# One float32 product replaced by three float32r products of rounded halves, in the first mixing step of an attention and feed-forward kernel

## Chip, cores and metric

The kernel runs on one core of one Trainium2 chip. The metric is the device time of one execution in microseconds (us). The kernel before takes 392.56 us (median of three runs, 390.33 to 393.99).

## What is computed

The input x has 32 samples of 64 channels by 1024 positions. The reference, cut to the parts that matter here:

```
att   = softmax(mlp(cond_128))                       # 32 x 8
agg_w = einsum('bk,koi->boi', att, weight)           # one 64x64 mixing matrix per sample
y     = einsum('boi,bih->boh', agg_w, x) + agg_b     # <- the product that changes
Q, K, V = y * q_bind, y * k_bind, y * v_bind         # 4 heads of 256 positions
x1    = x + (tril * sigmoid(4 * scale * Q K^T)) V
c     = grouped_conv9(x1) + ctx + bias               # 64 channels, 4 groups
out   = x1 + ffn(c)                                  # z = c A^T, 16 of 64 experts gated, B^T
```

The kernel never uses y for V itself; it needs y only for the scores, and V's part is made from x (attention times mixing matrix, times x). So y feeds the scores alone.

## The kernel before

Two samples make a pair (128 partitions), and there are 16 pairs. A pair passes three stages, a (attention), c (convolution) and f (feed-forward). Three pairs are in flight: each step of the program does a of pair n+1, c of pair n and f of pair n-1. The first four steps are written out, twelve run in a loop of two steps a round, two more drain the pipeline. Each engine has its own `step` with its work in a fixed, hand-written order, and semaphores join them; nothing is planned by a cost table. What stands later in an engine's order waits for what stands ahead.

Where float32r is used, an operand is split into a rounded part (`hi`, by ScalarE) and the rest (`lo`, by GpSimd or VectorE), and three products hi*hi, hi*lo and lo*hi are summed in PSUM.

The names around the change:

- `y_product` (L875 to L890, TensorE): eight 128x128 products a pair; stationary is a 128x128 block of x (`x_sb`), moving are the 128 columns of `wt_sb`, the two samples' mixing matrices on its diagonal. Float32.
- `x_high` (L508, ScalarE) and `x_low` (L437, GpSimd): they split x into `x_hi` and `x_lo`, one buffer each, for `attn_x` (L910), the float32r product late in the same step.
- `y_out` (L649, VectorE) adds the bias and writes `yT`; `bind_k` (L426, GpSimd) makes `kT` from it; `scores` (L892) multiplies the two.
- `z_product` (L937) and `out_product` (L974): float32r products with 264 and 512 moving columns; `conv` (L923): float32 with 128.
- In the prologue four products (L872) give the mixing matrices of all samples in two layouts, copied out of PSUM by ScalarE (L502) and VectorE (L621, L641). SP's queue puts those of the first two pairs straight into `wt_sb` and `wn_sb` (L331), all of them into DRAM (L342), and reads them back pair by pair (L289).

TensorE's order within a step, which sets the order of the rest: y_product(a), z_product(f), scores(a), first half of conv(c), m_product(a), turn(f), second half of conv(c), attn_x(a), out_product(f).

Of the kernel before, what the change touches and what calls it, by code (L numbers as in the profile page):

```python
# [28 lines left out]
F32 = mybir.dt.float32  # L29
# [6 lines left out]
P = 128  # L36
# [18 lines left out]
CH = 4  # L55
# [17 lines left out]
def adaln_attn_ffn_kernel(nc, x, pack_p, pack_m, bv, toep, a_t, b_t, out):  # L73
    ctx = ExitStack()
    with ctx:
# [11 lines left out]
        agg_t = nc.dram_tensor("agg_t", (B, S * S), F32, kind="Internal").ap()  # L87
# [32 lines left out]
        vraw = sb("vraw", [P, H, HD])  # L120
# [4 lines left out]
        wt_sb = [sb(f"wt_sb{i}", [P, P]) for i in range(2)]  # L125
# [11 lines left out]
        x_hi = sb("x_hi", [P, H, HD], F32R)  # L137
        x_lo = sb("x_lo", [P, H, HD], F32R)
        r_sb = sb("r_sb", [P, H, HD])
# [15 lines left out]
        agg_sb = [c_sb[:].rearrange("p q m -> p (q m)"), o_sb[:].rearrange("p j c -> p (j c)")]  # L155
# [118 lines left out]
        def _(sp):  # L274
# [7 lines left out]
            def load_weights(pair):  # L282

                n, par = number(pair), pair[1]
                wait(sp, m_mm, n - 1)
                for dst, src, done in ((wt_sb, agg_t, wt_in), (wn_sb, agg_n, wn_in)):
                    for j in range(2):
                        lo, hi = j * S, (j + 1) * S
                        sp.dma_start(dst[par][lo:hi, lo:hi],  # L289
                                     src[bass.ds(n * 2 + j, 1), :].rearrange("a (r c) -> (a r) c", c=S)  # L290
                                     ).then_inc(done[par], 16)
# [34 lines left out]
            for form, dst, done, acts, steps in ((0, wt_sb, wt_in, 4, 9), (1, wn_sb, wn_in, 5, 10)):  # L326
                sp.wait_ge(cond_act, acts)
                sp.wait_ge(cond_dve, steps)
                for b in range(4):
                    par, lo = b // 2, (b % 2) * S  # L330
                    sp.dma_start(dst[par][lo:lo + S, lo:lo + S],  # L331
                                 agg_sb[form][b:P:B, :]).then_inc(done[par], 16)
                if form == 0:
                    sp.wait_ge(bias_out, 16)
                    load_bias((0, 0))
                    load_bias((0, 1))
            sp.dma_start(toep_sb[:], toep).then_inc(toep_in, 16)
            sp.wait_ge(cond_act, 5)
            sp.wait_ge(cond_dve, 10)
            for form, dram in ((0, agg_t), (1, agg_n)):  # L340
                for c in range(CH):
                    sp.dma_start(dram[:, c * CW:(c + 1) * CW],  # L342
                                 agg_sb[form][c * B:(c + 1) * B, :]).then_inc(scratch_out, 16)
            sp.dma_start(b_raw[:], b_t).then_inc(b_in, 16)
            sp.wait_ge(scratch_out, 2 * CH * 16)
# [41 lines left out]
        def _(pool):  # L387
# [26 lines left out]
            for i in range(2):  # L414
                nc.gpsimd.memset(wt_sb[i][:], 0.0)
                last = nc.gpsimd.memset(wn_sb[i][:], 0.0)
# [20 lines left out]
            def x_low(pair):  # L437
                n, par = number(pair), pair[1]
                wait(pool, xhi_rdy, n + 1)
                wait(pool, ax_mm, n * 2)  # L440
                nc.gpsimd.tensor_tensor(x_lo[:], x_sb[par][:], x_hi[:].bitcast(F32),  # L441
# [8 lines left out]

            pool.wait_ge(v_step, 2)
# [9 lines left out]
            def step(a, c, f):  # L461
                if a is not None and not is_second(a):
                    bind_k(a)
                if a is not None:
                    x_low(a)
                if is_first(a):
                    bind_k((0, 1))
# [15 lines left out]
        def _(act):  # L483
# [16 lines left out]
            for form, bank in ((0, ps_z), (1, ps_c)):  # L500
                act.wait_ge(cond_mm, 7 + 2 * form)
                nc.scalar.activation(agg_sb[form][:, 0:512], bank[0][:], ACT.Copy).then_inc(cond_act, 1)  # L502

# [4 lines left out]
            def x_high(pair):  # L508
                n, par = number(pair), pair[1]
                wait(act, x_in[par], pair[0] * 16 + 16)  # L510
                wait(act, ax_mm, n * 2)
                wait(act, xlo_rdy, n)
# [49 lines left out]
            def step(a, c, f):  # L562
                if a is not None:
                    x_high(a)
# [540 lines left out]
```

## Time and profile before

| | |
|---|---|
| median of three runs | 392.56 us |
| profiled execution, its own time | 391.3 us |
| its span, first to last instruction | 389.4 us |
| TensorE matmul records (PE) busy | 361.7 us (93%), 2554 records |
| TensorE weight loads (PEld) busy | 334.7 us (86%) |
| VectorE (DVE) busy | 236.7 us (61%) |
| GpSimd (POOL) busy | 132.5 us (34%) |
| ScalarE (ACT) busy | 90.5 us (23%) |
| mean granted TensorE clock | 0.981 of full |

Matmul records overlap each other, since a next one starts before the one ahead has drained; a record's duration is therefore no measure of what it adds to a chain. The chain of waits is: it counts from end to end. Idle time in brackets behind a row says for what an instruction waited.

### The profile page before, as it was taken

What the parts mean: (1) busy time and instruction counts of PE and PEld (TensorE: products, weight loads), DVE (VectorE), ACT (ScalarE), POOL (GpSimd) and SP (SyncE); (2) the same over time, 40 slices, a digit from 0 to 9 for tenths busy, and PEclk for the clock granted to TensorE, in tenths of its full rate; (3) what the DMA queues carried; (4) which work ended last, traced back from release to release, by engine and by line L of the source; (5) the groups of instructions that cost most, each with busy time, mean ns of one, the idle gap of its engine ahead of it and who ended that gap; (6) DMA issues with size and microseconds to landing.
All of it is one profiled execution on the core that took longest, in us unless ns stands there. A gap on an engine that the chain in (4) does not pass through costs nothing.

```text
span 389.4 us, 7369 instructions
## 1 busy us (share of the span) xinstructions
PE 361.7 (93%) x2554; PEld 334.7 (86%) x2554; DVE 236.7 (61%) x588; ACT 90.5 (23%) x173; POOL 132.5 (34%) x94
## 2 busy tenths in 40 slices
PE   2985695999999999999999999999999999999995
PEld 1474695899898989899999989898989999998984
DVE  1768789638466556657483856655665748374542
ACT  4206421303122221304040212213130404021200
POOL 6556258140422424242414133242424240412010
PEclk9999699699999999999999999999999999999999
DMA  8459232024242515142332424151414233321302
GB/s 295 155 169 312 41 87 43 13 83 90 73 114 67 117 40 134 34 132 38 117 61 76 97 71 112 63 120 40 130 26 138 45 118 55 83 34 57 54 29 81
DMA packets 33886, 35.45 MB, mean 91 GB/s; under 512 B 8336, under 2 KB 26928, under 8 KB 33584
## 3 DMA queue, kind: packets, MB, share of 16 engines
q1 hardware_dynamic: 33824, 34.99, 33.3%
q10 hardware_dynamic: 48, 0.28, 0.2%
q8 instruction: 8, 0.13, 0.1%
q14 instruction: 6, 0.05, 0.0%
HBM read 17.22 MB, written 9.45 MB: 68 GB/s over the span
## 4 chain that ended last, share of the span: by engine, by line
PE 84%; DVE 11%; issue 2%; DMA 1%; ACT 1%; POOL 0%; DVEq 0%; POOLq 0%; ACTq 0%
PE ps_c L932 13%; PE ps_z L983 8%; PE ps_z L987 8%; PE ps_z L982 8%; PE ps_z L950 7%; PE ps_s L899 7%; PE ps_z L951 7%; PE ps_z L963 7%; PE ps_y L887 6%; PE ps_y L918 6%; DVE bm L664 2%; PE ps_s L907 2%; PE ps_t L971 2%; DVE rs L694 1%; DMA pp<-in_pack_p 1%
## 5 line engine op out<-in xcount | busy, mean ns | idle before, releaser
L447 POOL TENSOR_TENSOR c_lo<-c_sb,c_hi 128x1024 fp32r<-128x1024 f32 x16 | 38.4, 2402 | 154.9 <-ACT c_hi L560 154.9
L950 PE MATMUL ps_z<-a_hi,c_hi 128*128 128x264 f32 x240 | 64.1, 299 | 0.3 <-ACT c_hi L560 0.3
L932 PE MATMUL ps_c<-toep_sb,xg 128*128 128x128 f32 x512 | 63.9, 279 | 0.0
L932 PEld LDWEIGHTS ps_c<-toep_sb,xg 128*128 128x128 f32 x512 | 61.4, 196 | 0.0
L951 PE MATMUL ps_z<-a_lo,c_hi 128*128 128x264 f32 x240 | 60.6, 283 | 0.0
L790 DVE TENSOR_TENSOR o_sb<-ps_z,x_sb 128x512 f32<-128x512 f32 x32 | 22.1, 692 | 62.2 <-PE ps_z L987 62.2
L433 POOL TENSOR_TENSOR kT<-yT,qk 128x512 f32<-128x512 f32 x32 | 34.7, 1105 | 73.6 <-DVE yT L656 73.6
L982 PE MATMUL ps_z<-b_hi,zt_hi 128*128 128x512 f32 x128 | 50.5, 394 | 0.8 <-ACT zt_hi L553 0.8
L983 PE MATMUL ps_z<-b_lo,zt_hi 128*128 128x512 f32 x128 | 50.6, 396 | 0.0
L950 PEld LDWEIGHTS ps_z<-a_hi,c_hi 128*128 128x128 f32 x240 | 45.2, 188 | 0.5 <-issue 0.4
L951 PEld LDWEIGHTS ps_z<-a_lo,c_hi 128*128 128x128 f32 x240 | 45.3, 189 | 0.0
L441 POOL TENSOR_TENSOR x_lo<-x_sb,x_hi 128x1024 fp32r<-128x1024 f32 x16 | 38.2, 2390 | 3.0 <-ACT x_hi L513 3.0
L987 PE MATMUL ps_z<-b_hi,zt_lo 128*128 128x512 f32 x128 | 35.0, 395 | 0.0
L963 PE MATMUL ps_z<-a_hi,c_lo 128*128 128x264 f32 x240 | 34.2, 284 | 0.2 <-POOL c_lo L447 0.2
L899 PE MATMUL ps_s<-yT,kT 128*128 128x128 f32 x256 | 32.7, 283 | 1.5 <-POOL kT L433 1.5
L887 PEld LDWEIGHTS ps_y<-wt_sb,x_sb 128*128 128x128 f32 x240 | 30.6, 201 | 2.9 <-issue 1.8
L899 PEld LDWEIGHTS ps_s<-yT,kT 128*128 128x128 f32 x256 | 31.4, 199 | 1.8 <-POOL kT L433 1.8
L520 ACT ACTIVATE q_sb<-ps_z 128x16 f32<-128x16 f32 x15 | 2.8, 184 | 126.4 <-PE ps_z L963 126.4
L675 DVE COPY rs<-ps_t 128x64 f32<-128x64 f32 x16 | 3.6, 224 | 46.0 <-PE ps_t L958 46.0
L963 PEld LDWEIGHTS ps_z<-a_hi,c_lo 128*128 128x128 f32 x240 | 31.1, 188 | 0.4 <-POOL c_lo L447 0.4
L887 PE MATMUL ps_y<-wt_sb,x_sb 128*128 128x128 f32 x240 | 31.0, 285 | 0.2 <-DMA wt_sb<-c_sb 0.2
L982 PEld LDWEIGHTS ps_z<-b_hi,zt_hi 128*128 128x128 f32 x128 | 24.1, 188 | 5.9 <-DVE o_sb L790 1.0
(141 smaller groups left out, 572.6 us busy)
## 6 DMA issues: line engine op xcount, KB each, us to landing
xg<-x_sb SPq DMA_DIRECT2D x128, 64.5 KB, 2.5
x_sb<-in_x SPq DMA_DIRECT2D x16, 512.0 KB, 3.5
out<-o_sb SPq DMA_DIRECT2D x32, 256.0 KB, 2.0
a_raw<-in_a_t SPq DMA_DIRECT2D x1, 2112.0 KB, 11.4
bias_bc<-bias_d SPq DMA_DIRECT2D x16, 128.0 KB, 2.9
b_raw<-in_b_t SPq DMA_DIRECT2D x1, 2048.0 KB, 10.1
vraw<-in_bv SPq DMA_DIRECT2D x1, 512.0 KB, 5.9
toep_sb<-in_toep SPq DMA_DIRECT2D x1, 512.0 KB, 3.9
```

Of the source, the lines that this page charges most:

```text
L433: nc.gpsimd.tensor_tensor(kT[:, tiles], yT[:, tiles], qk[:, tiles].unsqueeze(2).to_broadcast([P, 4, P]), ALU.mult).then_inc(k_rdy, 1)
L441: nc.gpsimd.tensor_tensor(x_lo[:], x_sb[par][:], x_hi[:].bitcast(F32), ALU.subtract).then_inc(xlo_rdy, 1)
L447: nc.gpsimd.tensor_tensor(c_lo[:], c_sb[:], c_hi[:].bitcast(F32), ALU.subtract).then_inc(clo_rdy, 1)
L887: last = nc.tensor.matmul(y_banks(pair)[j][:, k * P:(k + 1) * P], x_sb[par][:, h, half * P:(half + 1) * P], wt_sb[par][:], start=True, sto ...
L899: last = nc.tensor.matmul(ps_s[:, h * P:(h + 1) * P], kT[:, 2 * h + k, :], yT[:, 2 * h + k, :], start=(k == 0), stop=(k == 1))
L932: last = nc.tensor.matmul(ps_c[j][:, g * P:(g + 1) * P], xg[:, j, g, k:k + M], toep_sb[:, g, k, :], start=(k == 0), stop=(k == 1))
L950: nc.tensor.matmul(bank, c_hi[:, q, :], a_hi[:, q, cols], start=(q == 0), stop=False)
L951: nc.tensor.matmul(bank, c_hi[:, q, :], a_lo[:, q, cols], start=False, stop=False)
L963: last = nc.tensor.matmul(bank, c_lo[:, q, :], a_hi[:, q, cols], start=False, stop=(q == Q - 1))
L982: nc.tensor.matmul(ps_z[j][:], zt_hi[:, k, :], b_hi[:, k, cols], start=(k == 0), stop=False)
L983: nc.tensor.matmul(ps_z[j][:], zt_hi[:, k, :], b_lo[:, k, cols], start=False, stop=False)
L987: last = nc.tensor.matmul(ps_z[j][:], zt_lo[:, k, :], b_hi[:, k, cols], start=False, stop=(k == NT - 1))
```

## The change

y is made by float32r products. The mixing matrices are split once, in the prologue, into `agg_th` (rounded, ScalarE copies both halves) and `agg_tl` (the rest, VectorE subtracts). `wt_sb`, its DRAM copy and its loads carry both parts; DMAs of the prologue that handled `agg_t` double in number, those of the steady steps carry two parts each. `x_hi` and `x_lo` become two buffers each, and `y_product` uses them: 16 products with `x_hi` (each block against `wt` hi and `wt` lo), then, behind a wait for `x_lo`, 8 with `x_lo` against `wt` hi. Therefore `x_low` moves ahead of `bind_k` in GpSimd's order, and x of the first two pairs is split in the prologue. `vraw` now shares its buffer with `r_sb`, and the prologue's mixing matrices lie in `c_hi` and `c_lo`.

```diff
...
-        agg_t = nc.dram_tensor("agg_t", (B, S * S), F32, kind="Internal").ap()
+        agg_t = nc.dram_tensor("agg_t", (B, 2, S * S), F32, kind="Internal").ap()
...
-        vraw = sb("vraw", [P, H, HD])
+        r_sb = sb("r_sb", [P, H, HD])
+        vraw = r_sb
...
-        wt_sb = [sb(f"wt_sb{i}", [P, P]) for i in range(2)]
+        wt_sb = [sb(f"wt_sb{i}", [P, 2, P], F32R) for i in range(2)]
...
-        x_hi = sb("x_hi", [P, H, HD], F32R)
-        x_lo = sb("x_lo", [P, H, HD], F32R)
-        r_sb = sb("r_sb", [P, H, HD])
+        x_hi = [sb(f"x_hi{i}", [P, H, HD], F32R) for i in range(2)]
+        x_lo = [sb(f"x_lo{i}", [P, H, HD], F32R) for i in range(2)]
...
-        agg_sb = [c_sb[:].rearrange("p q m -> p (q m)"), o_sb[:].rearrange("p j c -> p (j c)")]
+        agg_th = c_hi[:].rearrange("p q m -> p (q m)")
+        agg_tl = c_lo[:].rearrange("p q m -> p (q m)")
+        agg_n_sb = o_sb[:].rearrange("p j c -> p (j c)")
...
-                for dst, src, done in ((wt_sb, agg_t, wt_in), (wn_sb, agg_n, wn_in)):
-                    for j in range(2):
-                        lo, hi = j * S, (j + 1) * S
-                        sp.dma_start(dst[par][lo:hi, lo:hi],
-                                     src[bass.ds(n * 2 + j, 1), :].rearrange("a (r c) -> (a r) c", c=S)
-                                     ).then_inc(done[par], 16)
+                for j in range(2):
+                    lo, hi = j * S, (j + 1) * S
+                    sp.dma_start(wt_sb[par][lo:hi, :, lo:hi].bitcast(F32),
+                                 agg_t[bass.ds(n * 2 + j, 1), :, :].rearrange("a l (r c) -> (a r) l c", c=S)
+                                 ).then_inc(wt_in[par], 16)
+                for j in range(2):
+                    lo, hi = j * S, (j + 1) * S
+                    sp.dma_start(wn_sb[par][lo:hi, lo:hi],
+                                 agg_n[bass.ds(n * 2 + j, 1), :].rearrange("a (r c) -> (a r) c", c=S)
+                                 ).then_inc(wn_in[par], 16)
...
-            for form, dst, done, acts, steps in ((0, wt_sb, wt_in, 4, 9), (1, wn_sb, wn_in, 5, 10)):
-                sp.wait_ge(cond_act, acts)
-                sp.wait_ge(cond_dve, steps)
-                for b in range(4):
-                    par, lo = b // 2, (b % 2) * S
-                    sp.dma_start(dst[par][lo:lo + S, lo:lo + S],
-                                 agg_sb[form][b:P:B, :]).then_inc(done[par], 16)
-                if form == 0:
-                    sp.wait_ge(bias_out, 16)
-                    load_bias((0, 0))
-                    load_bias((0, 1))
-            sp.dma_start(toep_sb[:], toep).then_inc(toep_in, 16)
             sp.wait_ge(cond_act, 5)
             sp.wait_ge(cond_dve, 10)
-            for form, dram in ((0, agg_t), (1, agg_n)):
-                for c in range(CH):
-                    sp.dma_start(dram[:, c * CW:(c + 1) * CW],
-                                 agg_sb[form][c * B:(c + 1) * B, :]).then_inc(scratch_out, 16)
+            for b in range(4):
+                par, lo = b // 2, (b % 2) * S
+                for part, agg in ((0, agg_th), (1, agg_tl)):
+                    sp.dma_start(wt_sb[par][lo:lo + S, part, lo:lo + S].bitcast(F32),
+                                 agg[b:P:B, :].bitcast(F32)).then_inc(wt_in[par], 16)
+            sp.wait_ge(bias_out, 16)
+            load_bias((0, 0))
+            load_bias((0, 1))
+            sp.wait_ge(cond_act, 6)
+            sp.wait_ge(cond_dve, 11)
+            for b in range(4):
+                par, lo = b // 2, (b % 2) * S
+                sp.dma_start(wn_sb[par][lo:lo + S, lo:lo + S], agg_n_sb[b:P:B, :]).then_inc(wn_in[par], 16)
+            sp.dma_start(toep_sb[:], toep).then_inc(toep_in, 16)
+            for c in range(CH):
+                rows, cols = slice(c * B, (c + 1) * B), slice(c * CW, (c + 1) * CW)
+                for part, agg in ((0, agg_th), (1, agg_tl)):
+                    sp.dma_start(agg_t[:, part, cols], agg[rows, :].bitcast(F32)).then_inc(scratch_out, 16)
+                sp.dma_start(agg_n[:, cols], agg_n_sb[rows, :]).then_inc(scratch_out, 16)
             sp.dma_start(b_raw[:], b_t).then_inc(b_in, 16)
-            sp.wait_ge(scratch_out, 2 * CH * 16)
+            sp.wait_ge(scratch_out, 3 * CH * 16)
...
             def x_low(pair):
                 n, par = number(pair), pair[1]
                 wait(pool, xhi_rdy, n + 1)
-                wait(pool, ax_mm, n * 2)
-                nc.gpsimd.tensor_tensor(x_lo[:], x_sb[par][:], x_hi[:].bitcast(F32),
+                wait(pool, ax_mm, n * 2 - 2)
+                nc.gpsimd.tensor_tensor(x_lo[par][:], x_sb[par][:], x_hi[par][:].bitcast(F32),
                                         ALU.subtract).then_inc(xlo_rdy, 1)
...
+            x_low((0, 0))
...
             def step(a, c, f):
+                if a is not None and not is_first(a) and not is_second(a):
+                    x_low(a)
                 if a is not None and not is_second(a):
                     bind_k(a)
-                if a is not None:
-                    x_low(a)
                 if is_first(a):
+                    x_low((0, 1))
                     bind_k((0, 1))
...
             def x_high(pair):
                 n, par = number(pair), pair[1]
                 wait(act, x_in[par], pair[0] * 16 + 16)
-                wait(act, ax_mm, n * 2)
-                wait(act, xlo_rdy, n)
-                nc.scalar.activation(x_hi[:], x_sb[par][:], ACT.Copy).then_inc(xhi_rdy, 1)
+                wait(act, ax_mm, n * 2 - 2)
+                nc.scalar.activation(x_hi[par][:], x_sb[par][:], ACT.Copy).then_inc(xhi_rdy, 1)
+
+            x_high((0, 0))
+            for j in range(2):
+                act.wait_ge(cond_mm, 7 + j)
+                nc.scalar.activation(agg_th[:, j * 512:(j + 1) * 512], ps_z[j][:], ACT.Copy).then_inc(cond_act, 1)
+            act.wait_ge(cond_mm, 9)
+            nc.scalar.activation(agg_n_sb[:, 0:512], ps_c[0][:], ACT.Copy).then_inc(cond_act, 1)
+            x_high((0, 1))
...
-            dve.wait_ge(cond_mm, 8)
-            nc.vector.tensor_copy(agg_sb[0][:, 512:CW], ps_z[1][:]).then_inc(cond_dve, 1)
+            for j in range(2):
+                dve.wait_ge(cond_act, 4 + j)
+                cols = slice(j * 512, (j + 1) * 512)
+                nc.vector.tensor_tensor(agg_tl[:, cols], ps_z[j][:], agg_th[:, cols].bitcast(F32),
+                                        ALU.subtract).then_inc(cond_dve, 1)
...
             def y_product(pair):
                 n, par = number(pair), pair[1]
-                wait(pe, x_in[par], pair[0] * 16 + 16)
-                wait(pe, wt_in[par], pair[0] * 32 + 32)
+                wait(pe, xhi_rdy, n + 1)
+                wait(pe, wt_in[par], pair[0] * 32 + 64)
+                if not is_second(pair):
+                    wait(pe, r_rdy, n * 4)
+                else:
+                    pe.wait_ge(cond_dve, 10)
+                    pe.wait_ge(cond_act, 5)
                 for j in range(2):
-                    if not is_second(pair):
-                        wait(pe, r_rdy, n * 4 - 2 + 2 * j)
-                    else:
-                        pe.wait_ge(cond_dve, 9)
-                        pe.wait_ge(cond_act, 4)
+                    for k in range(4):
+                        h, half = 2 * j + k // 2, k % 2
+                        for part in range(2):
+                            nc.tensor.matmul(y_banks(pair)[j][:, k * P:(k + 1) * P],
+                                             x_hi[par][:, h, half * P:(half + 1) * P], wt_sb[par][:, part, :],
+                                             start=(k == 0 and part == 0), stop=False)
+                wait(pe, xlo_rdy, n + 1)
+                for j in range(2):
                     for k in range(4):
                         h, half = 2 * j + k // 2, k % 2
                         last = nc.tensor.matmul(y_banks(pair)[j][:, k * P:(k + 1) * P],
-                                                x_sb[par][:, h, half * P:(half + 1) * P],
-                                                wt_sb[par][:], start=True, stop=True)
+                                                x_lo[par][:, h, half * P:(half + 1) * P], wt_sb[par][:, 0, :],
+                                                start=False, stop=(k == 3))
                     last.then_inc(y_mm, 1)
...
-                wait(pe, xlo_rdy, n + 1)
+                par = pair[1]
                 wait(pe, m_rdy, n * 2 + 2)
                 for h in range(H):
-                    for i, (w, m) in enumerate(((m_hi, x_hi), (m_hi, x_lo), (m_lo, x_hi))):
+                    for i, (w, m) in enumerate(((m_hi, x_hi[par]), (m_hi, x_lo[par]), (m_lo, x_hi[par]))):
...
```

TensorE, in the loop: the end of one step's out_product and the start of the next step, where `y_product` stands. Before:

```order
L987 MATMUL ps_z<-b_hi,zt_lo 128x512 x4
L263 UNCONDITIONAL_BRANCH
L263 ISA
L232 ISA x2
L887 MATMUL ps_y<-wt_sb,x_sb 128x128 x8
L232 ISA x2
L950 MATMUL ps_z<-a_hi,c_hi 128x264
```

And after the change:

```order
L1012 MATMUL ps_z<-b_hi,zt_lo 128x512 x4
L265 UNCONDITIONAL_BRANCH
L265 ISA
L234 ISA
L234 REGISTER_ALU
L905 MATMUL ps_y<-wt_sb,x_hi 128x128 x16
L912 MATMUL ps_y<-wt_sb,x_lo 128x128 x8
L234 ISA x2
L975 MATMUL ps_z<-a_hi,c_hi 128x264
```

Eight float32 products have become twenty-four float32r products, at the same place.

GpSimd, one step of the loop (`kT` is `bind_k`, `x_lo` is `x_low`, `c_lo` is the convolution's low part). Before:

```order
L433 TENSOR_TENSOR kT<-yT,qk 128x512
L232 REGISTER_ALU
L433 TENSOR_TENSOR kT<-yT,qk 128x512
L232 REGISTER_ALU
L441 TENSOR_TENSOR x_lo<-x_sb,x_hi 128x1024
L232 ISA
L447 TENSOR_TENSOR c_lo<-c_sb,c_hi 128x1024
```

And after:

```order
L450 TENSOR_TENSOR x_lo<-x_sb,x_hi 128x1024
L234 REGISTER_ALU
L442 TENSOR_TENSOR kT<-yT,qk 128x512
L234 REGISTER_ALU
L442 TENSOR_TENSOR kT<-yT,qk 128x512
L234 ISA
L456 TENSOR_TENSOR c_lo<-c_sb,c_hi 128x1024
```

`x_lo` now stands right behind the `c_lo` of the step before, ahead of both `kT`.

## Rows read from the trace of the kernel before

**Rows 1.** Stretches: us; PE, PEld, DVE, ACT, POOL busy (instructions); PEclk, DMA share, GB/s
```profile
80.00:100.00 20.00, 20.00 (x153) 19.05 (x152) 12.46 (x35) 4.83 (x10) 6.79 (x4) 1.00 0.36 91
...
40.00:60.00 20.00, 17.22 (x123) 16.70 (x124) 15.25 (x25) 7.10 (x8) 8.42 (x5) 0.83 0.29 65
```

**Rows 2.** Chain that ended last, 150 to 172 us: start, us, what
```profile
156.41 0.43 PE ps_s L907 x2
...
159.07 1.43 PE ps_y L918 x12
...
165.15 0.94 PE ps_z L987 x4
166.09 1.78 PE ps_y L887 x16
```

**Rows 3.** Line L887 from 76 us on: count, duration, first and last start
```profile
L887 PE MATMUL ps_y<-wt_sb,x_sb x208: 272/275/275, 81.2 to 337.0; 128*128 128x128 f32 x104
```

**Rows 4.** Weight loads in order of time, 150.5 to 151.5 us
```profile
150.65 0.31 PEld L958 LDWEIGHTS ps_t<-pp,qT_sb 128*128 128x128 f32 x2
150.88 0.19 PEld L950 LDWEIGHTS ps_z<-a_hi,c_hi 128*128 128x128 f32 x1
150.99 0.19 PEld L951 LDWEIGHTS ps_z<-a_lo,c_hi 128*128 128x128 f32 x1
```

**Rows 5.** Groups by line and shape, matmuls (PE) and weight loads (PEld)
```profile
L958 PE MATMUL ps_t<-pp,qT_sb 128*128 128x64 f32 x32 | 5.2, 245 | 0.0
...
L932 PEld LDWEIGHTS ps_c<-toep_sb,xg 128*128 128x128 f32 x512 | 61.4, 196 | 0.0
...
L963 PEld LDWEIGHTS ps_z<-a_hi,c_lo 128*128 128x128 f32 x240 | 31.1, 188 | 0.4 <-POOL c_lo L447 0.4
```

**Rows 6.** In order of time, 158 to 172 us: ScalarE, GpSimd and VectorE
```profile
160.90 1.05 ACT L513 ACTIVATE x_hi<-x_sb 128x1024 fp32r<-128x1024 f32 x1
...
161.07 2.40 POOL L447 TENSOR_TENSOR c_lo<-c_sb,c_hi 128x1024 fp32r<-128x1024 f32 x1 [9.07 <-ACT c_hi L560]
...
163.42 0.69 DVE L790 TENSOR_TENSOR o_sb<-ps_z,x_sb 128x512 f32<-128x512 f32 x1 [1.85 <-PE ps_z L987]
...
166.73 1.29 DVE L782 TENSOR_TENSOR x_sb<-r_sb,x_sb 128x512 f32<-128x512 f32 x2
...
168.70 2.04 POOL L433 TENSOR_TENSOR kT<-yT,qk 128x512 f32<-128x512 f32 x2 [5.22 <-DVE yT L656]
170.69 2.39 POOL L441 TENSOR_TENSOR x_lo<-x_sb,x_hi 128x1024 fp32r<-128x1024 f32 x1
```

**Rows 7.** SP's queue in order of time, 163 to 177 us: DMA issues
```profile
167.64 1.24 SPq L289 DMA_DIRECT2D wt_sb<-agg_t  x2
```

**Rows 8.** Start-up in order of time, 12 to 24 us
```profile
14.48 0.69 DVE L621 COPY c_sb<-ps_z 128x512 f32<-128x512 f32 x1 [0.91 <-PE ps_z L872]
...
15.27 2.42 SPq L331 DMA_DIRECT2D wt_sb<-c_sb  x4
...
16.18 0.60 ACT L502 ACTIVATE o_sb<-ps_c 128x512 f32<-128x512 f32 x1 [2.81 <-PE ps_c L872]
...
18.09 3.75 PE L887 MATMUL ps_y<-wt_sb,x_sb 128*128 128x128 f32 x16 [0.24 <-DMA wt_sb<-c_sb]
```

**Rows 9.** Start-up in order of time, 28 to 63 us
```profile
29.89 3.73 ACT L506 ACTIVATE a_hi<-a_raw 128x4224 fp32r<-128x4224 f32 x1
...
34.64 2.44 POOL L441 TENSOR_TENSOR x_lo<-x_sb,x_hi 128x1024 fp32r<-128x1024 f32 x1 [2.97 <-ACT x_hi L513]
34.79 6.96 DVE L664 TENSOR_TENSOR bm<-mask_ts,bias_bc 64x64 f32<-64x64 f32 x2
37.04 4.63 POOL L470 TENSOR_TENSOR a_lo<-a_raw,a_hi 128x2112 fp32r<-128x2112 f32 x1
...
42.36 1.19 PE L907 MATMUL ps_s<-attnT,wn_sb 128*128 128x256 f32 x2 [6.85 <-DVE attnT L723]
...
55.65 4.09 POOL L433 TENSOR_TENSOR kT<-yT,qk 128x512 f32<-128x512 f32 x2 [0.26 <-DVE yT L656]
```

More of the change, by code:

```diff
@@ L414, in _ @@
             for i in range(2):
-                nc.gpsimd.memset(wt_sb[i][:], 0.0)
+                nc.gpsimd.memset(wt_sb[i][:].bitcast(F32), 0.0)
                 last = nc.gpsimd.memset(wn_sb[i][:], 0.0)
@@ L498, in _ @@
                                  ACT.Abs).then_inc(v_abs, 1)
-            for form, bank in ((0, ps_z), (1, ps_c)):
-                act.wait_ge(cond_mm, 7 + 2 * form)
-                nc.scalar.activation(agg_sb[form][:, 0:512], bank[0][:], ACT.Copy).then_inc(cond_act, 1)
             def weights_high(loaded, raw, high):
@@ L562, in step @@
             def step(a, c, f):
-                if a is not None:
+                if a is not None and not is_first(a) and not is_second(a):
                     x_high(a)
@@ L640, in _ @@
             dve.wait_ge(cond_mm, 10)
-            nc.vector.tensor_copy(agg_sb[1][:, 512:CW], ps_c[1][:]).then_inc(cond_dve, 1)
+            nc.vector.tensor_copy(agg_n_sb[:, 512:CW], ps_c[1][:]).then_inc(cond_dve, 1)
             def split_a():
@@ L832, in step @@
                     split_a()
-                    dve.wait_ge(scratch_out, 2 * CH * 16)
-                    dve.wait_ge(wt_in[1], 32)
+                    dve.wait_ge(scratch_out, 3 * CH * 16)
+                    dve.wait_ge(wt_in[1], 64)
                     dve.wait_ge(wn_in[1], 32)
```

## The prediction

> **What bounds the kernel.** I read the busy times by stretch first, to see where an engine is never idle. From 80 us on TensorE is busy in all of its 20 us, at the full granted clock; the start-up (40 to 60 us: 17.22 busy, clock 0.83) has holes [rows 1]. Then the chain of waits through one step: it stays on TensorE from piece to piece, y_product included, and nothing else stands between [rows 2]. So in the steady part each us that y_product gains or loses is a us of the step; in the start-up a hole may swallow it. From 76 us on y_product has 208 matmul records, 16 a pair, so 13 of the 16 pairs are in the steady part and three in the start-up [rows 3].
>
> **What y_product costs now.** The chain gives 1.78 us for its 16 records, 0.111 us each, so one float32 product of 128 columns costs 0.223 us [rows 2].
>
> **What it will cost.** 24 float32r products with 128 moving columns. The trace has none: its float32r products have 256 to 512 columns. The chain prices those: attn_x 1.43/12 = 0.119 us with 256 columns, out_product 0.94/4 = 0.235 with 512 [rows 2]. The line through both is 0.45 ns a column (0.116/256) plus 0.003 us, which would give 0.061 us at 128 columns, if streaming columns were all that counts. It is not all: each record has a weight load of 128 columns. L958 shows what happens when the columns are few. It is a float32 product of 64 columns, two records [rows 5]. A float32 record streams at 0.43/2 = 0.215 us for 256 columns [rows 2], so 64 would take 0.054. Yet its two loads start at 150.65 and 150.77 (150.65 + 0.31 less one load's 0.19), and the next at 150.88 and 150.99 [rows 4]. They come 0.11 us apart although the columns of L958 need half of that. I read this as a floor under every product that loads 128 columns of weights. The last of those starts is a float32r load behind a float32r load, and it comes 0.11 us after it too [rows 4]. Float32r loads last 188 ns, float32 ones 196 [rows 5], so the format does not make a load cheaper.
>
> So the bounds of one new product are 0.061 us (columns only) below and 0.223 us (it runs as a float32 product does, two records' worth) above. I take 0.111, the float32 record's value, since L958 shows the same floor at half the columns. Then y_product takes 24 x 0.111 = 2.67 us, 0.89 more than 1.78, and 13 steady pairs add **11.6 us**. The count of products is what hurts: rounding halves the passes of a product, and three products in place of one need 24 weight loads where 16 did.
>
> The Trainium skill ("TensorE: Matmul & The Clock Gate", Weight-path perf modes) says that fast weight loading is on for 128 weights whose type is not FP32. If float32r counted as such, the floor would fall and the price would go towards the lower bound; the equal 188 and 196 ns above speak against it. The same page (Back-to-back issue gap) has about 81 ns for a stream of load and matmul pairs with 128 columns; by that, y_product would take 1.94 us, and an estimate of the whole would be near 395 us.
>
> **The splits.** x_high and x_low are the same instructions as before; only their place moves. In ScalarE's order x_hi stays where it was, behind c_hi, and its 1.05 us end at 161.95, 4 us before y_product at 165.93 [rows 2, 6]. On GpSimd x_lo (2.39 us) moves from behind both kT to right behind c_lo (2.40 us from 161.07): it ends near 165.9, and the first product that needs it is the 17th, at 165.93 + 16 x 0.111 = 167.7 [rows 6]. 1.8 us are left: cost nothing. If this cover goes, TensorE waits in y_product, with z_product queued behind. kT stands behind x_lo in GpSimd's order, but it waits for y anyway, 5.22 us before [rows 6]. The first half of y is now done only 0.4 us ahead of the second instead of 0.9, since the x_lo products of both halves come last; y_out and kT move back with it, and scores, which needs them, stands behind the whole of z_product: nothing.
>
> **Moved waits.** y_product waits for all of r_rdy, not half; VectorE writes the last of r in attn_out, ahead of the final at 163.42, and y starts at 165.9 [rows 6]: nothing. The second x buffers drop waits that bind nobody.
>
> **DMAs.** The steady loads of wt stay two a pair, with twice the bytes (64 rows of two 256-byte pieces). Their issue took 1.24 us for two [rows 7]; if the double pieces doubled it, SP's regrouping of x1 would start 1.2 us later, but it gets 0.89 us from the longer y_product. Taken as nothing, at most +0.3 us a step, 4 us in all.
>
> **Start-up.** ScalarE copies both halves of the transposed matrices; the second is ready at 14.48, so rounded at 15.1 (0.60), and VectorE's subtraction (0.69) ends at 15.8 instead of 15.2; four DMAs instead of two, at 2.42/4 = 0.6 each, stand before the first y_product: together 1.8 us [rows 8]. That first y_product runs at the low clock: 3.75 us for 16 records, so some 1.7 more for 24 [rows 8]. These 3.5 us then meet a hole: VectorE's `bm`, two operations, took 6.96 us, since GpSimd was in x_lo (to 37.04) and then a_lo (37.04 + 4.63 = 41.67), and TensorE waited 6.85 for what follows [rows 9]. In the new order x_lo of that pair is already done, and a_lo can start when a_hi is done (29.89 + 3.73 = 33.6, plus 3.5 = 37.1), the same time as before. So most of the 3.5 us vanishes there. What comes back is residual, which may now stand behind a_lo as well (its 1.29 us [rows 6]). I take **+1.5 us** for the start-up, all three of its y_products included, and bound it by -1 (hole shortened) and +5 (all of it paid, residual too).
>
> **Sum.** The profiled execution took 391.3 us, 1.3 below the median of 392.56. 391.3 + 11.6 + 1.5 = 404.4; half of the 1.3 added, as an ordinary run of the new kernel should lie between: **405 us**.
>
> **Rivals.**
>
> 1. *Columns are all that counts* (14 in 100). Each product takes 0.061 us, y_product 1.46, 0.32 less than now: 13 x 0.32 = 4.2 gained, 0.5 left of the start-up, 387.6 us: faster. This is the case on the other side; it decides where the floor of a float32r load is under 0.074 us (24 x 0.074 = 1.78). For it: the straight line through 256 and 512 columns, with next to nothing left over. Against: L958. By the Trainium skill ("FP8 and Floating Point Precision", TensorE Precision Notes) true FP32 takes four passes through the array, and reduced precision is a mode of its own; by passes alone three products of one pass replace four. The trace agrees on the passes, two a record: 0.215 us against 0.119 at 256 columns [rows 2].
> 2. *A float32r product with few columns runs at the float32 rate* (13 in 100). 24 x 0.223 = 5.34 us, 3.56 more, 46.3 in the steady part, and some 6 in the start-up: 444 us. For it: the trace holds no float32r product under 256 columns, so nothing excludes it. Against: nothing in the line through 256 and 512 hints at a second regime.
> 3. *x_lo comes late* (5 in 100). GpSimd's two kT took 4.09 us in the start-up [rows 9] and 2.04 in the steady part [rows 6], so another engine can hold them up by 2.05. If x_lo were held up so, by attn_out or final on VectorE, the margin of 1.8 would be exceeded by 0.3 in each step: +4, 409 us. Against: c_lo starts beside attn_out and takes 2.40, no more than x_lo at its old place [rows 6].
>
> My forecast has 65 in 100, 3 are for something else.
>
> **Numbers.** The forecast's own range, with its start-up and DMA bounds, is 401 to 412 (start-up -2.5 and +3.5 from my value, DMAs +4, a floor of 0.109 or 0.119 in place of 0.111 less than 1 down and 2.5 up, not all at once). An intermediate floor (0.08 to 0.1 us) would reach down to 394, and rival 3 lies inside. 394 to 412 leaves out rival 2 and the better part of rival 1. A measurement here tells about 1% from no change. Faster by over 1% (under 388.6): 0.10, rival 1 mostly. Within 1% (to 396.5): 0.08, its rest and a floor near 0.08. Slower: 0.82.
>
> **What would show it.** Right: in the chain of the new kernel the 16 and 8 products of y_product take 1.8 and 0.9 us, starts 0.11 apart, TensorE still never idle after 80 us, a step of 22.1 us where it had 21.2 ((337.0 - 81.2 - 1.7)/12 [rows 3]). Starts 0.06 apart are rival 1, 0.22 rival 2. A wait at the 17th product for GpSimd's x_lo is rival 3. In the start-up the first y_product should start near 20 us, and m_product of the second pair at 42 to 45 us. I am wrong also if the longer start-up lowers the clock for longer than before.

## The result

The changed kernel takes 406.91 us (median of four runs, 405.8 to 407.81) against 393.27 us for the kernel before, measured alike: a ratio of 1.0359, 95% interval 1.0292 to 1.0425. It is slower; 405 had been forecast. A later set on one chip gave 406.49 and 1.0376 (1.0346 to 1.0407). The profiled execution took 407.77 us with a span of 406.0 us, 16.6 us more than the 389.4 of before.

The page of the changed kernel, busy us by engine:

```profile
span 406.0 us, 7630 instructions
...
PE 380.9 (94%) x2682; PEld 353.6 (87%) x2682; DVE 233.1 (57%) x589; ACT 91.1 (22%) x174; POOL 132.9 (33%) x94
```

128 more matmul records and as many more weight loads, 8 a pair; the other engines' busy time moved by under 4 us each. The stretches, with the columns of [rows 1]:

```profile
40.00:60.00 20.00, 13.60 (x99) 12.82 (x99) 15.00 (x21) 7.95 (x8) 7.37 (x3) 0.99 0.29 65
...
80.00:100.00 20.00, 20.00 (x149) 18.82 (x149) 11.00 (x32) 4.38 (x10) 6.80 (x4) 1.00 0.37 92
...
320.00:340.00 20.00, 20.00 (x151) 18.92 (x149) 11.38 (x32) 4.20 (x9) 6.80 (x4) 1.00 0.33 89
```

From 80 to 380 us, where the pipeline drains, TensorE is still never idle and at the full granted clock, so the steady part is priced by its chain. The chain of waits through one y_product, answering [rows 2]:

```profile
172.58 0.23 PE ps_z L1007
172.81 0.24 PE ps_z L1008
...
173.51 0.93 PE ps_z L1012 x4
174.44 1.73 PE ps_y L905 x16
176.17 0.89 PE ps_y L912 x8
177.07 0.18 PE ps_z L975
```

y_product takes 1.73 + 0.89 = 2.62 us where it took 1.78. All records of its two lines from 76 us on, answering [rows 3]:

```profile
L905 PE MATMUL ps_y<-wt_sb,x_hi x208: 222/274/277, 85.9 to 352.7; 128*128 128x128 f32 x104
...
L912 PE MATMUL ps_y<-wt_sb,x_lo x104: 273/274/275, 87.6 to 353.6; 128*128 128x128 f32 x104
```

Again 13 pairs in the steady part. The last y_product begins 15 records of 0.11 us ahead of 352.7, so twelve steps take 351.0 - 85.9 = 265.1, 22.09 us each, against 21.18 before: 0.91 more a step (0.84 of it inside y_product, the rest at the first product behind it). Twelve steps are 10.9 us, and the last y_product 0.85 more. What remains of the 16.6 lies in the start-up: the first steady y_product begins at 85.88 us, where it was 81.21. That is 4.7 us, three times what had been forecast. So in the two profiled executions the steady part made 11.8 of 16.6 us, the start-up 4.8. These two lie further apart than the medians, which differ by 13.6 us and by 14.4 in the later set. If the steady part's 11.8 holds there too, an estimate of what an ordinary execution loses in the start-up is 1.8 to 2.6 us.

### The profile page after: what moved, and what is told of

The parts are those of the page before. It is cut to its first block, busy times and chain, and to the rows that moved or that the text cites. A ratio compares the mean times of both kernels' runs of the same rounds, so it can differ in the third digit from the quotient of the medians.

```text
span 406.0 us, 7630 instructions
## 1 busy us (share of the span) xinstructions
PE 380.9 (94%) x2682; PEld 353.6 (87%) x2682; DVE 233.1 (57%) x589; ACT 91.1 (22%) x174; POOL 132.9 (33%) x94
## 4 chain that ended last, share of the span: by engine, by line
PE 86%; issue 4%; DVE 3%; POOL 3%; ACT 2%; DMA 2%; SPq 0%; DVEq 0%; POOLq 0%; ACTq 0%
PE ps_c L957 12%; PE ps_z L975 8%; PE ps_z L1008 7%; PE ps_z L1007 7%; PE ps_z L1012 7%; PE ps_z L976 7%; PE ps_z L988 7%; PE ps_s L924 7%; PE ps_y L905 6%; PE ps_y L943 5%; PE ps_y L912 4%; PE ps_s L932 2%; PE ps_t L996 2%; POOL a_lo L481 1%; DMA pp<-in_pack_p 1%
## 5 line engine op out<-in xcount | busy, mean ns | idle before, releaser
L957 PE MATMUL ps_c<-toep_sb,xg 128*128 128x128 f32 x512 | 62.3, 275 | 0.0
L976 PE MATMUL ps_z<-a_lo,c_hi 128*128 128x264 f32 x240 | 61.7, 287 | 0.0
L957 PEld LDWEIGHTS ps_c<-toep_sb,xg 128*128 128x128 f32 x512 | 59.7, 192 | 0.0
L975 PEld LDWEIGHTS ps_z<-a_hi,c_hi 128*128 128x128 f32 x240 | 46.1, 192 | 0.0
L905 PEld LDWEIGHTS ps_y<-wt_sb,x_hi 128*128 128x128 f32 x240 | 31.0, 203 | 7.8 <-issue 3.5
L905 PE MATMUL ps_y<-wt_sb,x_hi 128*128 128x128 f32 x240 | 30.8, 284 | 5.0 <-ACT x_hi L519 3.0
L924 PE MATMUL ps_s<-yT,kT 128*128 128x128 f32 x256 | 34.0, 290 | 1.2 <-POOL kT L442 1.2
L924 PEld LDWEIGHTS ps_s<-yT,kT 128*128 128x128 f32 x256 | 32.7, 206 | 1.4 <-POOL kT L442 1.4
```

The costliest lines, as they stand in the source:

```text
L905: nc.tensor.matmul(y_banks(pair)[j][:, k * P:(k + 1) * P], x_hi[par][:, h, half * P:(half + 1) * P], wt_sb[par][:, part, :], start=(k == 0 ...
L924: last = nc.tensor.matmul(ps_s[:, h * P:(h + 1) * P], kT[:, 2 * h + k, :], yT[:, 2 * h + k, :], start=(k == 0), stop=(k == 1))
L957: last = nc.tensor.matmul(ps_c[j][:, g * P:(g + 1) * P], xg[:, j, g, k:k + M], toep_sb[:, g, k, :], start=(k == 0), stop=(k == 1))
L975: nc.tensor.matmul(bank, c_hi[:, q, :], a_hi[:, q, cols], start=(q == 0), stop=False)
L976: nc.tensor.matmul(bank, c_hi[:, q, :], a_lo[:, q, cols], start=False, stop=False)
```

## Experiments

The theory to test was that a product's pace is set by loading its 128 columns of weights, 0.11 us, so that 24 records cost half as much again as 16. The rival: a float32r product with few moving columns is streamed at two passes a column, which at 128 columns gives nearly the same 0.107 us. The trace of before could not tell these apart, nor could the changed kernel's own. Three kernels each leave a part of `y_product` out to tell them apart; what they compute for y is therefore incomplete.

**y16: the number of records.** The 8 products with x_lo are left out.

```diff
-                            nc.tensor.matmul(y_banks(pair)[j][:, k * P:(k + 1) * P],
...
-                                             start=(k == 0 and part == 0), stop=False)
-                wait(pe, xlo_rdy, n + 1)
...
+                            last = nc.tensor.matmul(y_banks(pair)[j][:, k * P:(k + 1) * P],
...
+                                                    start=(k == 0 and part == 0), stop=(k == 3 and part == 1))
```

> The changed kernel without the 8 products with x_lo in y_product (y then lacks the term x_lo * wt_hi); splits, order and waits stay, the wait for x_lo moves to attn_x. Theory (each record that loads 128 columns of weights costs 0.11 us): y_product falls from 2.62 us to 16 x 0.11 = 1.75, the step from 22.1 to 21.2 us, 13 x 0.87 = 11.3 us less, and the start-up loses the x_lo wait and 8 cold records, 1 to 3 us: 392 to 395 us. Rival (products with few columns share something, so the last 8 are nearly free, or cost more than a third): the step changes by something other than 0.9 us.

Measured 391.01 us, ratio to before 1.0000 (0.9981 to 1.0019), 15 us under the changed kernel. In its chain, attn_x (L937, as long as before) and `y_product`:

```profile
161.49 1.44 PE ps_y L937 x12
...
168.50 1.73 PE ps_y L905 x16
```

The first and last steady y_product of y16, in order of time:

```profile
83.51 1.90 PE L905 MATMUL ps_y<-wt_sb,x_hi 128*128 128x128 f32 x16
...
337.99 1.90 PE L905 MATMUL ps_y<-wt_sb,x_hi 128*128 128x128 f32 x16
```

The step is (337.99 - 83.51)/12 = 21.21 us, that of the kernel before. Sixteen float32r records with 128 columns cost what sixteen float32 records cost; only their number matters. The time is 1 us under the range I had given. The step, which tells theory from rival, is 0.9 us shorter, as expected.

**cols64: half the moving columns.** 64 of 128 moving columns in all pairs but the first two.

```diff
+                w = P if isinstance(pair[0], int) and number(pair) < 2 else S
...
+                            nc.tensor.matmul(y_banks(pair)[j][:, k * P:k * P + w],
+                                             x_hi[par][:, h, half * P:(half + 1) * P], wt_sb[par][:, part, 0:w],
```

> The changed kernel with 64 in place of 128 moving columns in the 24 products of y_product of all pairs but the first two (half of the columns of y are then left out). Theory (weight load sets the pace): starts stay 0.11 us apart, y_product 2.6 us, time as after, 406 to 408. Rival (columns set the pace, a float32r product under 256 columns being streamed at two passes a column, 0.107 us at 128): starts 0.055 apart, y_product 1.35, 13 x 1.27 = 16 us less, 390.

Measured 407.09 us, ratio 1.0418 (1.0379 to 1.0457): no gain at all from half the columns. Its chain:

```profile
172.89 1.71 PE ps_y L906 x16
174.60 0.89 PE ps_y L913 x8
```

0.107 to 0.111 us a record, as with 128 columns. So the moving columns do not set the pace, at one pass or at two.

**wts64: half the stationary columns.** The same edit on the other operand, with 128 moving columns kept.

```diff
+                            nc.tensor.matmul(y_banks(pair)[j][0:w, k * P:(k + 1) * P],
+                                             x_hi[par][:, h, half * P:half * P + w], wt_sb[par][:, part, :],
```

> The changed kernel with 64 in place of 128 stationary columns in the 24 products of y_product of all pairs but the first two (half of the rows of y are left out), 128 moving columns as before. Theory (weight load): starts 0.055 to 0.065 us apart, y_product 1.3 to 1.6 us, 13 to 17 us less, 390 to 394. Rival (two passes a column): starts stay 0.107, 406 to 408. A third (a fixed cost of each record, whatever its size): both this and the run with 64 moving columns stay at 407.

Measured 390.42 us, ratio 0.9977 (0.995 to 1.0003). Its chain:

```profile
169.91 0.96 PE ps_y L906 x16
170.87 0.48 PE ps_y L913 x8
```

A record now costs 0.060 us, and y_product 1.44. With cols64 this shows that the stationary columns, the weights to be loaded, set the pace at 128 by 128: a fixed cost per record would have kept both runs at 407. The 0.060 also bounds the streaming of 128 float32r columns from above, so two passes a column (0.107) are refuted outright; the line through 256 and 512 columns had given 0.061. Which of the two, a load of 64 columns or the streaming of 128, sets the 0.060 itself these runs do not show. The weight loads of the two runs, by line and shape (the last number of each is the mean duration in ns):

```profile
L906 PEld LDWEIGHTS ps_y<-wt_sb,x_hi 128*64 128x64 f32 x224 | 15.5, 135 | 4.9 <-ACT x_hi L519 3.2
```

```profile
L906 PEld LDWEIGHTS ps_y<-wt_sb,x_hi 128*128 128x128 f32 x240 | 32.2, 210 | 7.8 <-issue 3.5 <-ACT x_hi L519 3.2
```

The first is wts64, the second cols64.

The Trainium skill ("TensorE: Matmul & The Clock Gate", LDWEIGHTS) has a load last its columns over 1.2 GHz, by which an estimate is 107 ns for 128 columns and 53 for 64. The 0.108 to 0.111 us from one record to the next agrees with the first and 0.060 is a little over the second; the duration in a load's own row does not, with 210 and 135 ns on average, and there the measurement decides. By the Trainium skill ("TensorE: Matmul & The Clock Gate", Weight-path perf modes) loads of 128 weights in types other than FP32 were measured about twice as fast. Here float32r shows no such thing: 0.108 to 0.111 us a record, against 0.111 for float32.

**moves: everything but the arithmetic.** The kernel before, y still float32 from x_sb, with the double buffers, the early splits and x_low ahead of bind_k.

```diff
...
+                if a is not None and not is_first(a) and not is_second(a):
+                    x_low(a)
                 if a is not None and not is_second(a):
                     bind_k(a)
-                if a is not None:
-                    x_low(a)
...
```

> The kernel before, y still one float32 product from x_sb, with the rest of the change that is no arithmetic: x_hi and x_lo double-buffered, x_low ahead of bind_k, both first pairs split in the prologue, vraw in r_sb's buffer. Theory (these moves are free in the steady part): step 21.2 us as before; start-up: a_lo starts when a_hi is done, 3.4 us sooner, so the hole at 35 to 42 us shrinks, 389 to 394 us. Rival (the moves themselves cost, VectorE and GpSimd holding each other up at new places): step over 21.4, 396 us or more.

Measured 390.08 us, ratio 0.996 (0.9934 to 0.9985). Its steady y_products begin at 81.12 and, the last, at 335.33 us: 21.18 us a step. So the new places of the splits cost nothing in the steady part, and nothing, net, in the start-up either (81.12 against 81.21). The hole (TensorE's idle time) ahead of the second pair's m_product shrank from 6.85 to 4.80 us, though m_product itself came at 42.37, no earlier than the 42.36 of before: VectorE's residual stood behind a_lo in its place (5.74 us where it took 1.30), and the products ahead of the hole came some 2 us later. The whole loss of the changed kernel is therefore in its 24 products and in what they wait for in the start-up.

**ahead: the third y_product's wait.** In the changed kernel's start-up the third y_product stands in wait, first for x_hi, then for x_lo. In order of time:

```profile
54.84 1.28 DVE L757 TENSOR_TENSOR c_sb<-ps_c,bias_bc 128x512 f32<-128x512 f32 x2
...
56.15 1.06 ACT L574 ACTIVATE c_hi<-c_sb 128x1024 fp32r<-128x1024 f32 x1 [3.33 <-DVE c_sb L757]
...
57.12 1.04 ACT L519 ACTIVATE x_hi<-x_sb 128x1024 fp32r<-128x1024 f32 x1
57.29 2.37 POOL L456 TENSOR_TENSOR c_lo<-c_sb,c_hi 128x1024 fp32r<-128x1024 f32 x1 [11.74 <-ACT c_hi L574]
...
58.21 2.52 PE L905 MATMUL ps_y<-wt_sb,x_hi 128*128 128x128 f32 x16 [2.97 <-ACT x_hi L519]
...
59.61 2.35 POOL L450 TENSOR_TENSOR x_lo<-x_sb,x_hi 128x1024 fp32r<-128x1024 f32 x1
...
62.01 1.97 PE L912 MATMUL ps_y<-wt_sb,x_lo 128*128 128x128 f32 x8 [1.29 <-POOL x_lo L450]
```

x_hi stands behind c_hi, c_hi behind the first convolution's eviction, and in this one step the convolution is the last thing TensorE does ahead of y_product; there is no out_product between them yet. In the kernel before y_product needed only x and covered this wait: it began right behind the convolution.

```profile
50.85 1.95 PE L887 MATMUL ps_y<-wt_sb,x_sb 128*128 128x128 f32 x16
53.06 0.36 PE L950 MATMUL ps_z<-a_hi,c_hi 128*128 128x264 f32 x1 [0.25 <-ACT c_hi L560]
...
68.98 1.19 PE L907 MATMUL ps_s<-attnT,wn_sb 128*128 128x256 f32 x2 [5.46 <-DVE attnT L723]
```

The experiment puts x_high and x_low of that pair a step earlier (and leaves them out at their old place).

```diff
...
                     nc.gpsimd.tensor_tensor(a_lo[:, 0:Q // 2], a_raw[:, 0:Q // 2], a_hi[:, 0:Q // 2].bitcast(F32),
                                             ALU.subtract).then_inc(split_lo_pool, 1)
+                    x_low((1, 0))
...
                 if is_second(a):
                     weights_high(b_in, b_raw, b_hi)
+                    x_high((1, 0))
...
```

> The changed kernel with one thing moved: x_hi and x_lo of the third pair stand ahead of c_hi and c_lo of the first in ScalarE's and GpSimd's order (a step earlier), as they need nothing of the convolution. Theory (the start-up cost 3 us more than forecast because the third y_product waits 3.0 us for x_hi and 1.3 for x_lo): both waits go, y_product of the third pair starts near 55 instead of 58.2 us, 402.5 to 404.5 us. Rival (what is saved there is given back in the next hole, where VectorE stands behind GpSimd's b_lo and TensorE behind VectorE): the two waits go, the time stays at 405.5 to 407.5.

Measured 405.06 us, ratio 1.0354 (1.032 to 1.0387). The wait for x_hi went and that for x_lo fell to 0.31, but since this was another chip than the changed kernel's, both were run again together:

> The changed kernel itself, unaltered, on one chip with the next run, since the run named ahead was timed beside the kernel before only, on another chip than the changed kernel. Ratio to before 1.036 to 1.042, 406 to 409 us; first y_product of the steady part at 84 to 86 us.

> The kernel of the run named ahead once more. Theory (the waits of the third y_product cost what they show, less what the next hole takes back, 2.8 us by the profiles): 2 to 3.5 us under after_again. Rival (all given back): within 1 us of it.

406.49 and 405.52 us, ratios 1.0376 (1.0346 to 1.0407) and 1.0343 (1.0313 to 1.0374). The theory falls, the rival stands, within its 1 us: of the 3.46 us of waits in the repeat 3.2 went, yet the medians differ by 1.0 us, and the intervals do not even separate that. The following m_product, first in the changed kernel, then in its repeat, then in ahead and in ahead_again:

```profile
76.14 0.67 PE L932 MATMUL ps_s<-attnT,wn_sb 128*128 128x256 f32 x2 [1.23 <-DVE attnT L740]
```

```profile
74.72 0.67 PE L932 MATMUL ps_s<-attnT,wn_sb 128*128 128x256 f32 x2
```

```profile
71.08 1.19 PE L937 MATMUL ps_s<-attnT,wn_sb 128*128 128x256 f32 x2 [4.57 <-DVE attnT L745]
```

```profile
72.83 0.67 PE L937 MATMUL ps_s<-attnT,wn_sb 128*128 128x256 f32 x2 [4.56 <-DVE attnT L745]
```

The hole ahead of it grew to 4.6 us, but that is only half of the account: m_product still came 3.3 us earlier (76.14 to 72.83) or 3.6 (74.72 to 71.08). From there to the first steady y_product TensorE is never idle and has the same work in every kernel, and here the clock counts:

| m_product to y_product, us | hole ahead, us | length, us | mean granted clock |
|---|---|---|---|
| changed kernel, 76.14 to 85.88 | 1.23 | 9.74 | 1.00 |
| its repeat, 74.72 to 84.46 | none | 9.74 | 1.00 |
| ahead_again, 72.83 to 84.19 | 4.56 | 11.36 | 0.85 |
| ahead, 71.08 to 83.07 | 4.57 | 11.99 | 0.80 |
| before, 68.98 to 81.21 | 5.46 | 12.23 | 0.79 |

After the long hole the granted clock fell to its lower level, 0.50 of full or 1.2 GHz, for a few us, and that cost 1.6 and 2.3 us. Between executions that begin alike, 1.7 us (85.88 to 84.19) and 1.4 us (84.46 to 83.07) of the gain are left, so "all given back" is not quite so either.

The pair of profiles of one and the same kernel shows something else. The second y_product, in the profile first of the changed kernel and then of its repeat:

```profile
29.92 3.65 PE L905 MATMUL ps_z<-wt_sb,x_hi 128*128 128x128 f32 x16
33.38 1.91 PE L912 MATMUL ps_z<-wt_sb,x_lo 128*128 128x128 f32 x8
```

```profile
30.05 1.98 PE L905 MATMUL ps_z<-wt_sb,x_hi 128*128 128x128 f32 x16
31.87 1.06 PE L912 MATMUL ps_z<-wt_sb,x_lo 128*128 128x128 f32 x8
```

The same 24 records took 5.37 us, 0.21 apart, and 2.88, 0.11 apart. I read this as the lower level of TensorE's clock in one execution and the full one in the other, since the 8 records at 62.01 above are as slow, 1.97 us, at a granted clock of 0.50. The profile's clock column does not show it here: it reads 1.00 for 30 to 32 us in both, with 12 records in one and 20 in the other. The first steady y_product began at 85.88 and 84.46 us. So of the start-up's 4.7 us, 1.4 goes with where the slow records happened to end, and 3.3 us is what both show.

**ahead_chunks, chunks_b, moves_chunks: the holes.** In [rows 9] two VectorE operations on 64 by 64 elements took 6.96 us beside GpSimd's x_lo and a_lo. These runs split GpSimd's halves of a_lo and b_lo into four instructions each, in the kernel of ahead, in the kernel before, and in that of moves.

```diff
...
-                    nc.gpsimd.tensor_tensor(a_lo[:, 0:Q // 2], a_raw[:, 0:Q // 2], a_hi[:, 0:Q // 2].bitcast(F32),
-                                            ALU.subtract).then_inc(split_lo_pool, 1)
+                    for q in range(Q // 2):
+                        last = nc.gpsimd.tensor_tensor(a_lo[:, q], a_raw[:, q], a_hi[:, q].bitcast(F32),
+                                                       ALU.subtract)
+                    last.then_inc(split_lo_pool, 1)
...
```

> The same, and GpSimd's halves of a_lo and b_lo in four instructions each in place of one. Theory (VectorE's operations on two SBUF operands wait only for the GpSimd instruction that runs, not for the queue): no VectorE operation takes over 2 us beside them, the holes shrink by 3 to 6 us against the run before, 398 to 402. Rival (VectorE gets in only when GpSimd has nothing left): one VectorE operation still takes 4 us or more, time as without the pieces.

> The kernel before with GpSimd's halves of a_lo and b_lo in four instructions each. Theory as in ahead_chunks: bm falls from 6.96 us to 3 or less, the hole of 6.85 us at 35 to 42 us and that at 63 to 69 shrink, 385 to 389 us against 391.5. Rival: unchanged.

> The kernel before with the moves (double-buffered, earlier splits; y still one float32 product) and the four pieces. Theory: the moves take x_lo out of GpSimd's way ahead of a_lo, the pieces let VectorE in: 1 to 3 us under chunks_b, 384 to 387 us, and faster than both kernels. Rival (both attack the same hole): as chunks_b within 1 us.

Measured: ahead_chunks 402.99 us, ratio 1.0289 (1.0258 to 1.032), 2 us under ahead, which ran beside it, but short of the 3 to 6 expected and above the range of 398 to 402; chunks_b 386.37 us, ratio 0.986 (0.9834 to 0.9886), in its range, though `bm` fell to 3.62 us and not to 3; moves_chunks 387.82 us, ratio 0.9899 (0.9867 to 0.9931), 1.5 us above chunks_b, which is neither the theory's gain nor within the rival's 1 us. In order of time, chunks_b:

```profile
35.12 3.62 DVE L669 TENSOR_TENSOR bm<-mask_ts,bias_bc 64x64 f32<-64x64 f32 x2
38.78 1.42 DVE L728 SCALAR_TENSOR_TENSOR attnT<-th,mask_st 128x256 f32<-128x256 f32 x1
40.12 1.51 DVE L732 SCALAR_TENSOR_TENSOR cprod<-th,bm 128x256 f32<-128x256 f32 x1
...
35.00 2.41 POOL L441 TENSOR_TENSOR x_lo<-x_sb,x_hi 128x1024 fp32r<-128x1024 f32 x1 [3.60 <-ACT x_hi L518]
37.37 5.44 POOL L471 TENSOR_TENSOR a_lo<-a_raw,a_hi 128x528 fp32r<-128x528 f32 x4
...
40.34 1.19 PE L912 MATMUL ps_s<-attnT,wn_sb 128*128 128x256 f32 x2 [4.50 <-DVE attnT L728]
...
65.57 1.19 PE L912 MATMUL ps_s<-attnT,wn_sb 128*128 128x256 f32 x2 [4.06 <-DVE attnT L728]
```

bm fell from 6.96 to 3.62 us, and the holes from 6.85 and 5.46 to 4.50 and 4.06. attnT and cprod, elsewhere 0.43 and 0.42, take 1.42 and 1.51: each now waits about 1 us, less than one piece (5.44/4 = 1.36), and then gets in. The Trainium skill ("SBUF — State Buffer", SBUF: two separate sides) describes this as one pair of ports that VectorE, with two operands in SBUF, and GpSimd lock for a whole instruction. The traces agree (`bm` took 0.46 us at 46.62 us of the changed kernel, where GpSimd was idle, and 6.96 beside it before), and chunks_b shows that the lock is passed on between instructions. chunks_b is faster than both kernels, by 1.4% (small, but clear of the noise) and some 5%, and it is the kernel before with two instructions cut in four each.

In moves_chunks the first hole is as in chunks_b (4.58 us), the second is shorter (2.32), and in the profiled execution the clock stayed at 1.00 behind it. That execution took 385.32 us and one other 385.38, under all but one of chunks_b's six. The other four took 387.28 to 388.63 at a mean granted clock of 0.982 to 0.987, against 0.994 and 0.996 in the two quick ones. That fits a fall of the clock behind that hole, but no trace of the four shows it.

## Why the prediction was right, and where not

- **What bounds the kernel**: right. TensorE without a pause from 80 to 380 us after the change, and the step grew by just what y_product grew.
- **The price of a float32r record with 128 columns**: 0.111 us taken between 0.061 and 0.223; measured 0.108 (hi) and 0.111 (lo). y_product 2.62 us against 2.67 forecast; the 13 pairs 11.8 us against 11.6. That the weight load is the reason was an inference from four loads, two of them L958's [rows 4]; cols64 and wts64 show it.
- **Rival 1** (columns count) is refuted by cols64, in which the columns were halved for nothing. Its price of 0.061 us is met only with 64 columns of weights, where a record costs 0.060. **Rival 2** (0.223 us) is refuted by the 0.108 to 0.111 us of the changed kernel itself.
- **The splits and rival 3**: right in the steady part. x_lo runs from 83.40 to 85.79 us, the first product that needs it starts at 87.61: 1.8 us of margin, as forecast, and the run moves has the step of before. But "x_hi ends 4 us before y_product" and that margin were read in the steady part alone. For the third pair there is no out_product ahead of y_product, both covers are absent, and it waited 2.97 and 1.29 us (2.82 and 0.64 in the repeat). The prediction had not looked at that step.
- **DMAs**: right that they cost nothing; the two loads of wt mostly take 1.53 to 1.55 us to issue where they took 1.24, and TensorE waits for none of them in the steady part.
- **Start-up**: the term that was mis-sized, +1.5 forecast, +4.7 in the profile and +3.3 in its repeat, inside the bound of +5. The first y_product began at 19.92, near 20 as forecast. Then things were missed or too small, as the lateness of the profiled execution against before shows: the second y_product began 3.3 us late, the second m_product 5.3, the third y_product 7.4, the third m_product 7.2 and the first steady y_product 4.7. Missed were these: the second y_product too can have its records 0.21 us apart (5.37 us where the 16 of before took 1.95), the sign that the prediction had named for a low clock that lasts longer; m_product of the second pair came at 47.69 us, and 44.64 in the repeat, where 42 to 45 had been forecast; and the third y_product waits.

  Two things gave time back. The first hole absorbed 3.8 us (6.85 to 3.02), as the prediction said of it, and the next one 4.2 (5.46 to 1.23), which it had not counted on. And behind that shorter hole the clock stayed at 1.00 where it had fallen in the kernel before, 9.74 us instead of 12.23 for the same work, 2.5 us. This is also why removing the third y_product's waits gave so little: it brought the long hole back, and the low clock with it.

  How much of the 3.3 us belongs to the longer load chain of the prologue and how much to the 24 more records there was not separated. In the profiled execution of y16, with 8 fewer each, the steady part began at 83.51, between the 81.21 of before and the 85.88 of the changed kernel, but that was the slowest of its ten.

The total of 405 came within 2 us in part by luck. The large term was exact. Against the profiled execution the sum of 404.4 is 3.4 us short, 3.2 of them in the start-up; against the median only 1.9 are left, as 0.6 had been added and the profiled execution was the second slowest of its four.

## What to carry to other kernels

Count weight loads before passes: a product of 128 by 128 with 128 moving columns is paced by its load, so splitting a float32 product (two loads) into three float32r ones (three loads) makes it half as long again. With 256 moving columns an estimate from [rows 2] is 3 x 0.119 = 0.36 us against 0.43, so there the split pays, before its other costs. Price a moved instruction at every step of the pipeline, the written-out first ones too: what covers it in the steady part may not exist there. Count a hole of TensorE with the clock behind it: here one of 4.6 us cost 1.6 to 2.3 us more in low clock. And where TensorE waits for VectorE while VectorE and GpSimd both read two SBUF operands, keep GpSimd's instructions short.

## What was not expected

Of 3.2 us of waits that were taken away the medians show 1.0 (ahead_again against after_again); a longer hole and the low clock behind it took the rest. The slow records at the start ended before or after the second y_product in two executions of one kernel, worth 2.5 us there and 1.4 us of it still at 85 us. And two long GpSimd instructions, cut in four each, gave 1.4% in a kernel whose steady part is bound by TensorE alone.
